# Softmax division moved behind the output projection; expert stages as one stream with a float32r first layer

### What does this kernel compute?

```python
def ffn(h):                                        # 8 experts, hidden width 512, top 1
    x = h.reshape(T, D)
    probs = softmax(x @ gate_w.T + gate_b)
    idx, top_prob = argmax(probs), max(probs)
    # at most capacity = ceil(1.25 * T / 8) = 1280 tokens for each expert, the rest are dropped
    buf = zeros(E, capacity, D).at[idx, pos].add(x * keep)
    hdn = relu(einsum('ecd,edf->ecf', buf, w1) + b1)
    eout = einsum('ecf,efd->ecd', hdn, w2) + b2
    return eout[idx, pos] * top_prob * keep

def attn(x):                                       # 16 heads of 64
    h = layernorm(x) * ln_scale + ln_bias
    c_q, c_kv = h @ w_down_q.T, h @ w_down_kv.T    # both 64 wide
    q, k = rope(c_q @ w_up_q.T), rope(c_kv @ w_up_k.T)
    v = c_kv @ w_up_v.T
    out = softmax(q @ k.T / 8) @ v
    return out @ w_out.T + x

x = x + 0.5 * ffn(layernorm(x))
x = x + attn(layernorm(x))
x = x + 0.5 * ffn(layernorm(x))
```

### Which lines change?

In attention the values leave PSUM undivided (`values_out`). `project` multiplies the 64 rows of each head by themselves, head 0 into the bank that held the values and head 1 into another. `add_out` then multiplies each head's tile by its reciprocal, a number for each row, and adds it to `x`: eight instructions of 128 columns. The transposes of the reciprocals (`spread`), their copy (`spread_out`) and the broadcast copies are gone. TensorE's third transposes and the first half of the values now stand ahead of the wait for the addition.

In the expert stages the 24 chunks of a stage run as one sequence. The first layer is made of three float32r products (high by high, low by high, high by low parts); VectorE splits `w1` for each expert and the inputs for each chunk. The first two experts' weights are loaded ahead of the stage, and VectorE, not GpSimd, waits for the rows of two experts earlier to be stored.

```diff
             def project(n):
                 c = n % PAIRS
                 pe.wait_ge(a_o, n + 1)
+                pe.wait_ge(a_raw, 2 * min(n + 3, STEPS))
                 for j in range(GT):
-                    last = pe.matmul(ps[:, M_BANK, j * D:(j + 1) * D], oT[:, c % 2, j * P:(j + 1) * P], wvo[:, c, :],
-                                     start=True, stop=True)
+                    for h in range(2):
+                        r = h * DH
+                        last = pe.matmul(ps[:, (O_BANK, M_BANK)[h], j * D:(j + 1) * D],
+                                         oT[r:r + DH, c % 2, j * P:(j + 1) * P], wvo[r:r + DH, c, :],
+                                         start=True, stop=True)
                 last.then_inc(a_y, 1)
...
                 scores(n, n % 2, 1)
                 scores(n, n % 2, 2)
-                if n >= 1:
-                    spread(n - 1, n + 1 < STEPS)
                 turn(n, 0)
...
                 scores(n, n % 2, 3)
+                turn(n, 2)
+                if n >= 1:
+                    pe.wait_ge(a_half, n)
+                values(n, 0)
                 if n >= 1:
                     pe.wait_ge(a_add, n + 2)
...
-                turn(n, 2)
-                values(n, 0)
...
             def values_out(n, par):
                 dve.wait_ge(a_y, n + 1)
-                dve.wait_ge(a_bcs, n + 1)
                 dve.wait_ge(a_pv, n * 2 + 6)
-                nc.vector.tensor_tensor(oT[:, par, :], ps[:, O_BANK, :], bcs[:, :], ALU.mult).then_inc(a_o, 1)
+                nc.vector.tensor_copy(oT[:, par, :], ps[:, O_BANK, :]).then_inc(a_o, 1)

             def add_out(n, b):
                 dve.wait_ge(a_y, n + 3)
-                nc.vector.tensor_tensor(xt(b, 0, GT), ps[:, M_BANK, :], xt(b, 0, GT), ALU.add).then_inc(a_add, 1)
+                dve.wait_ge(a_recip, n + 1)
+                for h, bank in enumerate((O_BANK, M_BANK)):
+                    for j in range(GT):
+                        last = V.scalar_tensor_tensor(xt(b, j), ps[:, bank, j * D:(j + 1) * D], rden[:, h, j:j + 1],
+                                                      xt(b, j), ALU.mult, ALU.add)
+                    if h == 0:
+                        last.then_inc(a_half, 1)
+                        dve.wait_ge(a_half, n + 1)
+                last.then_inc(a_add, 1)
...
                     for h in range(FC):
-                        pe.matmul(ps[:, 2 + h, 0:w * P], w1s[:, par, h * P:(h + 1) * P], xT[:, k, 0:w * P],
-                                  start=True, stop=True).then_inc(f.h, 1)
+                        for t, (part, low) in enumerate(((0, 0), (1, 0), (0, 1))):
+                            last = pe.matmul(ps[:, 2 + h, 0:w * P], ql[:, e % 2, part, h * P:(h + 1) * P],
+                                             qh[:, low, q % 2, 0:w * P], start=(t == 0), stop=(t == 2))
+                        last.then_inc(f.h, 1)
...
+                for q in range(EXP * len(CHUNKS) + 2):
+                    if q < EXP * len(CHUNKS):
+                        transposes(q)
+                    if q >= 2:
+                        rows(q - 2)
+                    if q < EXP * len(CHUNKS):
+                        hidden(q)
...
+                def split(e):
+
+                    if e >= 2:
+                        dve.wait_ge(f.h, (e - 1) * len(CHUNKS) * FC)
+                    dve.wait_ge(f.w1[e % 2], e // 2 * 16 + 16)
+                    V.tensor_copy(ql[:, e % 2, 0, :], w1s[:, e % 2, :]).then_inc(f.w1_split, 1)
+                    dve.wait_ge(f.w1_split, e * 2 + 1)
+                    V.tensor_tensor(ql[:, e % 2, 1, :], w1s[:, e % 2, :], ql[:, e % 2, 0, :].bitcast(F32), ALU.subtract
+                                    ).then_inc(f.w1_split, 1)
+
+                def lows(q, w):
+
+                    dve.wait_ge(f.trc, q + 1)
+                    V.tensor_tensor(qh[:, 1, q % 2, 0:w * P], ps[:, q % 2, 0:w * P],
+                                    qh[:, 0, q % 2, 0:w * P].bitcast(F32), ALU.subtract).then_inc(f.trl, 1)
```

More of the change, by code:

```diff
@@ L131, in macaron_kernel @@
         oT = sb("oT", [P, 2, SEQ])
-        bcs = sb("bcs", [P, SEQ])
         negmax = sb("negmax", [P, 2, 2])
@@ L137, in macaron_kernel @@
         xh = sb("xh", [P, SEQ])
-        rdx = sb("rdx", [P, GT, 2 * LAT])
         pT = arena[:, :, :].rearrange("p a (h c q) -> p a h c q", h=2, c=GT)
@@ L193, in __init__ @@
                 self.routed = s("routed")
-                self.slot = s("slot")
+                self.slot = s("slot") if r else None
                 self.scat = [s(f"scat{k}") for k in range(RING if r == 0 else RB)]
@@ L201, in __init__ @@
                 self.trc = s("ex_trc")
+                self.trl = s("ex_trl")
+                self.w1_split = s("ex_w1_split")
                 self.h = s("ex_h")
@@ L209, in __init__ @@
                 self.oid = s("ex_oid")
-                self.kept = s("ex_kept")
-                self.xrow = s("xrow")
+                self.xrow = s("xrow") if r else None
         ffn = [Ffn(0, RESID, y_d), Ffn(1, RW, out_d)]
@@ L243, in macaron_kernel @@
         a_recip = sem("a_recip")
-        a_rden = sem("a_rden")
         a_t = sem("a_t")
@@ L247, in macaron_kernel @@
         a_pTb = sem("a_pTb")
-        a_bc = sem("a_bc")
-        a_bcs = sem("a_bcs")
+        a_half = sem("a_half")
         a_pv = sem("a_pv")
@@ L313, in _, with weights @@
                     sp.dma_start(dst, src).then_inc(s_load, 16)
+            def weights(f, e):
+                sp.dma_start(w1s[:, e % 2, :], w1_d[:, e * FF:(e + 1) * FF]).then_inc(f.w1[e % 2], 16)
+                sp.dma_start(w2s[:, e % 2, :, :], w2_d[:, e * FF:(e + 1) * FF].rearrange(
+                    "p (c d) -> p c d", d=D)).then_inc(f.w2[e % 2], 16)
             def ffn_dma(f, scattered, zeroed=None):
+                for e in range(2) if f.width == RESID else ():
+                    weights(f, e)
                 for par, k in scattered:
@@ L332, in ffn_dma @@
                         rows(0)
-                        sp.dma_start(w1s[:, par, :], w1_d[:, bass.ds(e * FF, FF)]).then_inc(f.w1[par], 16)
+                        if e >= 2:
+                            weights(f, e)
                         rows(1)
-                        sp.dma_start(w2s[:, par, :, :], w2_d[:, bass.ds(e * FF, FF)].rearrange(
-                            "p (c d) -> p c d", d=D)).then_inc(f.w2[par], 16)
                         rows(2)
@@ L351, in store_x @@
                              ).then_inc(s_out, 16)
-            sp.wait_ge(ffn[0].kept, EXP + 2)
+            for par in range(2):
+                sp.wait_ge(ffn[0].stored[par], EXP // 2 * 16 * XT)
             load_y(0)
@@ L380, in _ @@
                     swap(n + 1)
+                if n in (2, 3):
+                    weights(ffn[1], n - 2)
                 if c == 0 and b < BATCH - 1:
@@ L478, in store_rows @@
                                     rows_out[par][:, j, :], None).then_inc(f.stored[par], 16)
-                        pool.wait_ge(f.stored[par], i * (16 * XT) + 16 * XT)
-                        pool.sem_inc(f.kept, 1)
+                for par in range(2):
+                    pool.wait_ge(f.stored[par], EXP // 2 * 16 * XT)
             def rotate(n, par):
@@ L624, in experts @@
             def experts(f):
[L625 to L638, removed]
+                for q in range(EXP * len(CHUNKS)):
+                    e, c = divmod(q, len(CHUNKS))
+                    w = CHUNKS[c][1]
+                    act.wait_ge(f.tr, q + 1)
+                    act.copy(qh[:, 0, q % 2, 0:w * P], ps[:, q % 2, 0:w * P]).then_inc(f.trc, 1)
+                    for h in range(0, FC, 2):
+                        act.wait_ge(f.h, q * FC + (h + 1))
+                        act.activation(hid[q % 2][:, h, 0:w * P], ps[:, 2 + h, 0:w * P], ACT.Relu,
+                                       bias=b1[:, e * FC + h:e * FC + h + 1]).then_inc(f.hs, 1)
             def raw(n, z):
@@ L669, in evac @@
                          ps[:, T_BANK, :].rearrange("p (c q) -> p c q", c=GT)).then_inc(a_pTa, 1)
-            def spread_out(n):
-                if n >= 1:
-                    act.wait_ge(a_o, n)
-                act.wait_ge(a_bc, n + 1)
-                act.copy(bcs[:, :], ps[:, M_BANK, :]).then_inc(a_bcs, 1)
             def pair(n):
@@ L689, in pair @@
                     evac(n - 1, 1 - par, GT - 1)
-                    spread_out(n - 1)
                 exps(n, par, 1)
@@ L706, in pair @@
                 exps(n, par, 3)
+                evac(n, par, 2)
                 if c == 2 and route:
@@ L715, in pair @@
                     l_out_v(b + 1)
-                evac(n, par, 2)
             f = ffn[0]
@@ L757, in _ @@
             evac(STEPS - 1, 1, GT - 1)
-            spread_out(STEPS - 1)
             n = BATCH - 1
@@ L803, in experts, with transposes, hidden, rows @@
                 pe.sem_inc(f.hv, 2)
-                def transposes(q, par, c):
+                def transposes(q):
+                    e, c = divmod(q, len(CHUNKS))
```

(123 more changed lines are left out.)

### What does the profiler show before the change?

The page is one execution under the profiler, slowest core; times in us unless marked ns, Lnnn a source line. Parts: engine busy times, 40 slices in busy tenths (PEclk is TensorE's granted clock), DMA queues, the critical chain, the costliest instruction groups (busy, mean ns, idle before and its releaser), DMA issues.

```text
span 2388.6 us, 45830 instructions
## 1 busy us (share of the span) xinstructions
PE 2216.5 (93%) x16032; PEld 1563.8 (65%) x16032; DVE 1549.2 (65%) x3060; ACT 1546.6 (65%) x3721; POOL 1712.2 (72%) x1702
## 2 busy tenths in 40 slices
PE   4489759999999999999999999999999999995996
PEld 4367536666666666666666666766666667664675
DVE  7534336777777777777777777777777777764343
ACT  4222147787777777777777777778787878773221
POOL 5734557777878778787877787878787878774344
PEclk9999869999999999999999999999999999998998
DMA  8354211212112121212121212121212121211431
GB/s 261 104 191 158 82 49 37 67 39 65 55 53 63 45 63 51 66 45 63 45 63 45 64 53 67 41 67 41 67 48 65 49 67 41 63 41 40 142 127 64
DMA packets 99379, 170.73 MB, mean 71 GB/s; under 512 B 17360, under 2 KB 35152, under 8 KB 98832
## 3 DMA queue, kind: packets, MB, share of 16 engines
q1 hardware_dynamic: 88912, 144.59, 18.9%
q0 software_dynamic: 10240, 23.22, 2.8%
HBM read 36.38 MB, written 47.48 MB: 35 GB/s over the span
## 4 chain that ended last, share of the span: by engine, by line
PE 86%; POOL 3%; DVE 2%; ACT 2%; issue 1%; DMA 1%; SPq 0%; DVEq 0%; ACTq 0%; POOLq 0%
PE ps L933 19%; PE ps L918 19%; PE ps L905 18%; PE ps L890 7%; PE ps L821 6%; PE ps L834 6%; PE ps L954 5%; PE ps L946 3%; POOL ql L505 1%; PE ps L809 1%; PE ps L867 1%; PE ps L782 1%; POOL slot_rows L463 1%; PE ps L872 1%; ACT probs L660 1%
## 5 line engine op out<-in xcount | busy, mean ns | idle before, releaser
L1258 DVE TENSOR_REDUCE negmax<-ps 128x2 f32<-128x1024 f32 x512 | 613.9, 1219 | 255.3 <-PE ps L905 253.7
L660 ACT ACTIVATE probs<-ps,negmax 128x512 f32<-128x512 f32 x1024 | 696.7, 688 | 86.1 <-DVE negmax L1258 81.2
L918 PE MATMUL ps<-ident,probs 128*128 128x128 f32 x4096 | 541.9, 276 | 4.8 <-DVE x L1291 2.2
L918 PEld LDWEIGHTS ps<-ident,probs 128*128 128x128 f32 x4096 | 460.1, 141 | 95.7 <-ACT arena L668 50.1
L491 POOL TENSOR_TENSOR qk<-rope_t,rope 128x512 f32<-128x512 f32 x256 | 327.7, 1283 | 262.6 <-ACT rope_t L646 240.4
L933 PE MATMUL ps<-arena,ckv 128*64 128x256 f32 x4096 | 498.6, 386 | 0.9 <-DVE arena L1265 0.9
L1265 DVE COPY arena<-ps 128x512 f32<-128x512 f32 x512 | 352.5, 689 | 97.6 <-PE ps L918 96.4
L933 PEld LDWEIGHTS ps<-arena,ckv 128*64 128x64 f32 x4096 | 271.6, 137 | 154.4 <-issue 42.6
L505 POOL TENSOR_TENSOR ql<-qk,qh 128x512 fp32r<-128x512 f32 x256 | 327.1, 1299 | 51.9 <-ACT qh L653 51.5
L500 POOL TENSOR_TENSOR qk<-qk,rope_t 128x512 f32<-128x512 f32 x256 | 327.3, 1278 | 36.7
L668 ACT COPY arena<-ps 128x512 f32<-128x512 f32 x512 | 303.3, 592 | 76.6 <-PE ps L918 76.6
(11 more groups left out here) (135 smaller groups left out, 2670.8 us busy)
## 6 DMA issues: line engine op xcount, KB each, us to landing
rope_t<-rope_t SPq DMA_DIRECT2D x512, 128.0 KB, 2.1
stack<-parts SPq DMA_DIRECT2D x64, 256.0 KB, 4.1
slot_rows<-zeros SPq DMA_DIRECT2D x8, 1290.0 KB, 8.3
arena<-slot_rows SPq DMA_DIRECT2D x16, 516.0 KB, 5.3
slot_rows<-zeros SPq DMA_DIRECT2D x1, 5200.0 KB, 21.7
arena<-slot_rows SPq DMA_DIRECT2D x16, 260.0 KB, 4.0
expert_rows<-zeros SPq DMA_DIRECT2D x16, 256.0 KB
w1s<-in_w SPq DMA_DIRECT2D x16, 256.0 KB, 4.4
```

What stands on the lines that cost most here:

```text
L660: act.activation(probs[:, v % 2 * 2 + h, :], ps[:, S_BANK + v % 2 * 2 + h, :], ACT.Exp, bias=negmax[:, v % 2, h:h + 1], accum_out=den[:, p ...
L918: last = pe.transpose(ps[:, T_BANK + h, c * P:(c + 1) * P], probs[:, v % 2 * 2 + h, c * P:(c + 1) * P], ident[:, :])
L1258: nc.vector.tensor_reduce(negmax[:, v % 2, :], ps[:, S_BANK + v % 2 * 2:S_BANK + v % 2 * 2 + 2, :], AX, ALU.max, negate=True).then_inc(a_m ...
```

### How long did it take before?

| what | before |
|---|---|
| time, median of 3 runs | 2,389.83 us (2,388.48 to 2,391.01) |
| the profiled execution: its own time | 2,390.38 us |
| the profiled execution: its span | 2,388.6 us |
| TensorE busy | 2,216.5 us, 93% |
| VectorE busy | 1,549.2 us, 65% |
| ScalarE busy | 1,546.6 us, 65% |
| GpSimd busy | 1,712.2 us, 72% |
| attention, 333 to 2,190 us: TensorE, VectorE, ScalarE, GpSimd busy | 1,839.73, 1,332.48, 1,411.38, 1,459.16 us |
| first experts, 120 to 276 us: TensorE, VectorE busy | 147.43, 60.50 us |
| second experts, 2,207 to 2,372 us: TensorE, VectorE busy | 154.13, 69.41 us |
| TensorE on the chain that ended last | 86% of the span |

### What did the forecast say?

The prediction took TensorE to bound the kernel in attention and both expert stages. From 2,390 us it took 51 for attention (0.4 us in each of 128 pairs) and 35 for the experts, giving 2,304 us, range 2,265 to 2,350.

### Faster or slower?

Change in run time: +1.4%.

The changed kernel takes 2,423.63 us, the median of four runs (2,418.59 to 2,426.30), against 2,390.39 us for the kernel before: 1.0138 times as long, with a 95% interval of 1.0119 to 1.0157. It was forecast faster and is slower.

What follows compares the result with a forecast made beforehand.

Steps and rivals of the forecast that it cites:

- I count 0.15 us of new waiting: Attention: VectorE's additions precede the pair's last row maximum, so the last transposes wait 0.15 us more for its exponentials.
- How long an addition is: Attention, VectorE: one addition of 0.69 us becomes eight of about 0.28 us each, 2.2 us.
- Half-row projection: Attention, TensorE: eight products on half the rows, two halves running beside each other, stay near 148.2 us.
- The feared slower case: Attention: half-row products one after another, 1.1 us more a pair, exponentials 0.4 us later; near 2,476 us; slower 0.06.
- What TensorE was relieved of: Attention: the four transposes spreading the reciprocals leave TensorE, 0.66 us a head pair, counted as 0.55 for overlap.
- GpSimd as close behind: Attention: a pair's first weight load already waits 0.41 us for GpSimd's rotation, so not all TensorE saves is time.
- The expert stages: Both expert stages: 29 us from the float32r first layer, 9 from removed waits, less 3 for splitting; 35 us gained.
- 9 were forecast for these waits: Expert stages: one stream removes two waits of 0.77 us at each start of an expert pair, 9 us over both.
- the 3 us for splitting: Expert stages: splitting on VectorE gives 3 us back.
- The chance of 0.92 for a faster kernel: Whole kernel: chance 0.92 of being faster, beside 0.02 for the same and 0.06 for slower.

### Why was the prediction wrong?

The forecast was 2,304 us, 51 us from attention and 35 from the expert stages; measured are 2,423.6.

**The main cause.** In each of 128 pairs, eight multiply-and-add instructions on VectorE, 2.3 us, replace one addition of 0.69 us, and they stand ahead of the pair's last row maximum. The exponentials, ScalarE's copies and through them TensorE's next up-projection and transposes wait for that maximum; in one pair of eight the up-projection waits for VectorE's own copies, which stand behind the additions too (27.5 us of its idle time, 9.6 with a short addition). With the eight replaced by one short addition and all else kept, the kernel took 2,327.4 us in place of 2,423.6: 96.2 us, or 0.75 us a pair. The whole attention part of the change costs 71.0 us (with the expert stages' change alone the kernel took 2,352.6), so without the long additions it would have been a gain of 25.2.

**The step that failed** is "I count 0.15 us of new waiting". In the traces TensorE sat idle in attention for 8.7 us before the change and for 125.1 us after it, 0.91 us more a pair; 0.71 of that went when the additions were made short. The length of the additions was foreseen (2.2 us, measured 2.3), and so was their place. Their wait was mis-sized at a fifth of what it is. The forecast names one wait alone, that of the last transposes for the last exponentials. Two things were passed over. Other work queues behind those exponentials on ScalarE: its third copy, of transposed probabilities (0.59 us), and in some pairs the copy of small work for a neighbouring sequence (0.69 us on the chain), for which the up-projection waits because both use one bank of PSUM. And the change moved the small work behind the values, so that in one pair it starts 4.9 us after the projection in place of 1.9, and only one set of scores (0.9 us) is left to cover its copy. After the change TensorE idled 69.6 us ahead of the up-projections and 48.6 ahead of the transposes of the probabilities, before it 8.8 and 4.8; with the short addition it was 17.8 and 11.7. So the new order alone is not the cause: it needs the late exponentials. Putting the old order back with the long additions gave 2,591.7 us. The old order with a short addition was not run.

**That it is the place as much as the length:** with four of the eight additions moved behind the maximum, in all but the first pair of a sequence, the kernel took 2,390.0 us, 33.7 less, though VectorE was as busy. In five of a sequence's eight pairs that made them as fast as with the short addition (15.41 us became 14.24 in one of them, and 14.24 is what the short addition gives); in one more, TensorE waited 1.3 us for the moved additions themselves.

**How long an addition is** was right: 0.28 us was forecast. In the trace eight of 128 columns follow each other in 2.29 us, 0.286 each (a single record lasts 0.344, as neighbours overlap), and one of 512 columns takes 0.69. The Trainium skill, on the page "VectorE: DVE Perf Modes", section "The TRN2 errata — SBUF-src ops pay a fixed extra latency per instruction", gives a float32 tensor_tensor addition as (N + 151) / 0.96 ns and measured 691 ns for 512 columns; an estimate by it for 128 columns is 291 ns. This trace agrees for 512 columns read from PSUM (0.69 us), and for the pace of the multiply-and-adds (0.286). An estimate by that page: cutting 512 columns into four costs 4 x 291 - 691 ns, 0.47 us more for each head; in the trace four take 1.14 us, 0.45 more than one.

**Half-row projection:** the forecast that the halves run beside each other was right. It was busy for 149.7 us in sixteen instructions a pair, 148.2 before in eight. The next scores started 0.91 to 0.92 us after its start, 1.09 before, a gain that the forecast did not count. The Trainium skill, on the page "TensorEngine Tiling (Array Packing)", section "Tiling Modes", says that different tiles can load weights and multiply in parallel; the trace agrees for halves of 64 rows. The feared slower case, halves one after another, did not happen.

**What TensorE was relieved of** was forecast as 0.55 us a pair, for the transposes of the reciprocals. In the stretch around the projection 0.57 us went, and that it is so near is luck: from the start of ScalarE's fourth copy of probabilities to the end of VectorE's copy of the values, where the transposes were, it is 0.39 (4.83 to 4.44), and the projection, forecast to stay, gave 0.18. Over the whole of attention TensorE was busy for 51.3 us less with the short addition (1,835.4 to 1,784.1), 0.40 a pair, and idle for 25.0 more (8.7 to 33.7), 0.20 a pair. That leaves 0.20 a pair, which is what the times say too (25.2 / 128), where the forecast had 0.55 less the 0.15. The idle time lies in single pairs: the up-projection waits for VectorE's copies (9.6 us in all, 0.3 before), the scores wait for GpSimd's low parts (18.4 us, 10.5 before), and the transposes wait for the exponentials (10.1 us, 1.1 before). GpSimd's share of the chain of waits is 12% there, 3% before. The forecast named GpSimd as close behind, but took nothing off for it. None of these waits was tested by itself.

**The expert stages:** forecast 35 us, measured 36.6 with that part alone. A full chunk's first layer went from 3.67 to 3.00 us in twelve float32r products, within the forecast 0.6 to 0.9, and the waits of 0.77 us between pairs of experts went. TensorE's idle time ahead of the first layer fell from 12.3 to 6.0 us, where 9 were forecast for these waits. From one expert to the next it takes 17.0 us in place of 19.6, which would be 42 us for sixteen; what gives back the difference to 36.6 is not shown, and the 3 us for splitting were not measured by themselves. The chance of 0.92 for a faster kernel rested on attention as well, and there it failed.

### What carries over to other kernels?

Moving work off the busiest engine pays only as far as the others stay out of its way: before adding microseconds to an engine that is 65% busy, find what stands behind the new work in its queue, and follow that through every queue and every shared buffer to the busiest engine, not only to the first wait. Where the work must be cut into short instructions, issue first what others wait for (here the row maximum), then the part that nobody needs soon. An order of work that hides one wait may uncover another, so try the change of order and the change of work apart.

### What did the runs show of the hardware?

With the long additions and the old order, TensorE waited 1.7 to 2.2 us in nearly every pair, and the granted clock fell to the lower of its two levels (1.2 GHz; the other is 2.4) 39 times within attention, though TensorE was busy for 1,819.5 of 2,050 us there; in the changed kernel, idle for 125.1 us of its attention, it fell twice, and with one short addition, idle for 33.7, never. A product of the values took 3.51 us at a granted clock of 0.90 in place of 1.95. The 39 stretches are 146.8 us long and can have cost at most 73 of the 168 us by which that kernel was slower than the changed one. That the waits bring the low stretches is seen only in that the two come together in these runs; if so, a wait that recurs in every pair costs more than itself.
